# Handing over the two ends of a layer-norm stage: an earlier table load, a shared copy, an addition by channels

### What does this kernel compute?

```python
z = einsum('bikc,bkjc->bijc', p2, z12) + einsum('bikc,bjkc->bjic', p3, z13)
z = sigmoid(_lin(r, g5_w, g5_b)) * _lin(_ln(z, ln5_w, ln5_b), l5_w, l5_b)
z = elu(z)
x = x + transpose(z, (0, 3, 1, 2))
t = x.reshape(1, 32 * 128, 128)          # rows
t = t + ffn(_ln_t(t))                    # top 2 of 8 experts, 128 -> 512 -> 128
```

### What was edited?

The preload of the table for Ln and Exp moves from behind the last einsum copy on ScalarE to the first einsum chunk. The last einsum copy is split: two channels on ScalarE, and two, which TensorE now writes to bank 3, on VectorE. For chunk 7 the minimum with zero moves from VectorE to ScalarE, as Relu of the negated value, and the Exp after it negates again. GpSimd adds only chunks 0 to 5 to x. VectorE adds chunks 6 and 7 together, in four instructions of eight channels and 32 j; TensorE's transposes of x wait for the channels that they read, while the statistics wait for all four.

```diff
         def elu_exp(act, n):
+            if n == 7:
+                act.wait_ge(s["u5"], 8)
+                act.activation(um[:, n % 2, :], sig5[:, 16 * n:16 * n + 16, :].rearrange("p j c -> p (j c)"), ACT.Relu,
+                               scale=-1.0).then_inc(s["um5"], 1)
             act.wait_ge(s["um5"], n + 1)
...
-            act.activation(ue[:, n % 2, :], um[:, n % 2, :], ACT.Exp).then_inc(s["ue5"], 1)
+            act.activation(ue[:, n % 2, :], um[:, n % 2, :], ACT.Exp, scale=-1.0 if n == 7 else 1.0)\
+                .then_inc(s["ue5"], 1)
...
-            for n in range(7):
+            for n in range(6):
                 x_add(pool, n)
...
-                        o = bank[4 + n % 4][:, v * P:(v + 1) * P]
+                        o = bank[3 if c >= C - 2 else 4 + n % 4][:, v * P:(v + 1) * P]
...
                     pe.wait_ge(s["einc"], 8)
+                    pe.wait_ge(s["tzd"], 5)
...
-                pe.wait_ge(s["x2"], 8)
+                pe.wait_ge(s["x2"], 7 + n // 2)
...
             def z_copy(n):
                 act.wait_ge(s["ein"], n + 1)
-                act.activation(Zt[:, :, 4 * n:4 * n + 4].rearrange("p j c -> p c j"),
-                               bank[4 + n % 4][:, :].rearrange("p (c j) -> p c j", c=4), ACT.Copy).then_inc(s["einc"], 1)
+                w = 2 if n == 7 else 4
+                act.activation(Zt[:, :, 4 * n:4 * n + w].rearrange("p j c -> p c j"),
+                               bank[4 + n % 4][:, 0:w * P].rearrange("p (c j) -> p c j", c=w), ACT.Copy)\
+                    .then_inc(s["einc"], 1)
...
                     tz_copy(n + 2)
+                if n == 0:
+                    act.preload_act_table_set("natural_log_exp_and_others")
                 if n >= 0:
                     z_copy(n)
...
-            act.preload_act_table_set("natural_log_exp_and_others")
...
+            dve.wait_ge(s["ein"], 8)
+            dve.tensor_copy(Zt[:, :, C - 2:C].rearrange("p j c -> p c j"),
+                            bank[3][:, 2 * P:4 * P].rearrange("p (c j) -> p c j", c=2)).then_inc(s["tzd"], 1)
...
-                dve.wait_ge(s["u5"], n + 1)
-                dve.tensor_scalar(um[:, n % 2, :], U, 0.0, None, ALU.min).then_inc(s["um5"], 1)
+                if n < 7:
+                    dve.wait_ge(s["u5"], n + 1)
+                    dve.tensor_scalar(um[:, n % 2, :], U, 0.0, None, ALU.min).then_inc(s["um5"], 1)
...
-            x_add(dve, 7)
-
-            dve.wait_ge(s["x2"], 8)
+            dve.wait_ge(s["x2"], 6)
+            dve.wait_ge(s["y5"], 8)
+            for q in range(4):
+                c = slice(8 * q, 8 * q + 8)
+                dve.tensor_tensor(X[:, c, 96:P], X[:, c, 96:P], sig5[:, 96:P, c].rearrange("p j c -> p c j"), ALU.add)\
+                    .then_inc(s["x2"], 1)
+
+            dve.wait_ge(s["x2"], 10)
             for c in range(C):
                 dve.bn_stats(bn[:, c, :], X[:, c, :]).then_inc(s["tbn"], 1)
```

More of the change, by code:

```diff
@@ L341, in _ @@
             sp.wait_ge(s["p_set"], 1)
-            sp.wait_ge(s["x2"], 8)
+            sp.wait_ge(s["x2"], 10)
             sp.dma_start(xrows.ap()[0:C * P, :].rearrange("(i c) w -> i (c w)", c=C),
```

### What does the profiler show before the change?

The page is one execution under the profiler, slowest core; times in us unless marked ns, Lnnn a source line. Parts: engine busy times, 40 slices in busy tenths (PEclk is TensorE's granted clock), DMA queues, the critical chain, the costliest instruction groups (busy, mean ns, idle before and its releaser), DMA issues.

```text
span 379.6 us, 7033 instructions
## 1 busy us (share of the span) xinstructions
PE 314.5 (83%) x2133; PEld 261.6 (69%) x2133; DVE 242.9 (64%) x637; ACT 220.6 (58%) x394; POOL 160.0 (42%) x165
## 2 busy tenths in 40 slices
PE   6999899899897998840549999888882999999990
PEld 4444786677697565420439998777772899999980
DVE  4688737459810368979817887566551588788870
ACT  1789759659756697330327886565650455555540
POOL 3350072810000034710067777777773255555451
PEclk9999999999999999995559999999997999999995
DMA  8850492000001920000512222222223333333110
GB/s 248 277 231 9 131 342 77 0 0 3 2 2 38 336 70 0 1 2 1 235 45 60 86 76 81 74 74 74 71 85 100 107 99 106 103 102 105 48 35 0
DMA packets 21085, 33.52 MB, mean 88 GB/s; under 512 B 5094, under 2 KB 14987, under 8 KB 20410
## 3 DMA queue, kind: packets, MB, share of 16 engines
q1 hardware_dynamic: 16282, 23.99, 20.2%
q0 software_dynamic: 4256, 9.08, 8.0%
q10 hardware_dynamic: 512, 0.00, 0.1%
HBM read 19.14 MB, written 14.99 MB: 90 GB/s over the span
## 4 chain that ended last, share of the span: by engine, by line
PE 55%; DVE 17%; POOL 9%; issue 8%; ACT 6%; DMA 3%; POOLq 0%; DVEq 0%; ACTq 0%; SPq 0%
PE bank L699 14%; PE bank L708 13%; POOL brows L443 5%; DVE Z L1028 5%; POOL ZA L435 4%; PE bank L533 4%; PE bank L476 3%; PE bank L511 2%; DMA ZA<-xrows,idx 2%; PE bank L610 2%; PE bank L609 2%; PE bank L630 2%; PE bank L692 2%; DVE ZA L197 2%; PE bank L637 2%
## 5 line engine op out<-in xcount | busy, mean ns | idle before, releaser
L699 PE MATMUL bank<-xgT,p2T 128*128 128x128 f32 x608 | 85.3, 285 | 4.8 <-ACT p2T L876 4.5
L708 PE MATMUL bank<-Z,p2T 128*128 x608 | 81.7, 277 | 2.0 <-ACT p2T L870 2.0
L699 PEld LDWEIGHTS bank<-xgT,p2T 128*128 128x128 f32 x608 | 76.6, 198 | 8.6 <-issue 8.3
L870 ACT ACTIVATE p2T<-p2T 128x512 f32<-128x512 f32 x76 | 47.6, 626 | 51.0 <-DVE p2T L1220 51.0
L708 PEld LDWEIGHTS bank<-Z,p2T 128*128 128x128 f32 x608 | 74.1, 192 | 2.7 <-issue 2.5
L1220 DVE TENSOR_TENSOR p2T<-bank,b1T 128x512 f32<-128x512 f32 x76 | 52.5, 691 | 25.8 <-PE bank L699 21.1
L448 POOL DMA_INDIRECT out<-ZA x38 | 37.3, 982 | 47.1 <-DVE ZA L1235 42.7
L435 POOL DMA_INDIRECT ZA<-xrows,idx x38 | 37.3, 982 | 32.6 <-DVE idx L1206 21.4
L876 ACT ACTIVATE p2T<-Z 128x512 f32 x76 | 46.6, 614 | 0.0
L443 POOL DMA_INDIRECT brows<-ZA x38 | 38.2, 1005 | 11.6 <-issue 10.1
L226 POOL TENSOR_TENSOR XR<-XR,ZA 128x512 f32<-128x512 f32 x7 | 10.7, 1532 | 67.7 <-DVE ZA L221 67.7
(11 more groups left out here) (214 smaller groups left out, 499.0 us busy)
## 6 DMA issues: line engine op xcount, KB each, us to landing
brows<-blank SPq DMA_DIRECT2D x1, 5016.0 KB
ZA<-brows SPq DMA_DIRECT2D x38, 132.0 KB, 2.2
Z<-in_z SPq DMA_DIRECT2D x4, 1024.0 KB, 9.0
xrows<-XR SPq DMA_DIRECT2D x1, 2176.0 KB, 6.6
Z<-in_w SPq DMA_DIRECT2D x1, 2048.0 KB, 9.6
ZA<-xrows,idx POOLq DMA_INDIRECT x38, 2.6
brows<-ZA POOLq DMA_INDIRECT x38, 2.5
out<-ZA POOLq DMA_INDIRECT x38, 2.4
```

Source lines behind the costliest of these rows:

```text
L699: mm = pe.matmul(bank[2 + n % 2][:, k * P:(k + 1) * P], w1t[:, n % 2, k * P:(k + 1) * P], xgT[:, n % 2, :], start=True, stop=True)
L708: mm = pe.matmul(bank[6 + n % 2][:, 0:P], hg[:, n % 2, k * P:(k + 1) * P], w2s[:, bass.ds(e * F + k * P, P)], start=(k == 0), stop=(k == K ...
L870: act.activation(hg[:, n % 2, :], hs[:, n % 2, :], ACT.Gelu).then_inc(s["fge"], 1)
```

### How long did it take before?

| | |
|---|---|
| time, median of 3 runs | 381.84 us |
| profiled execution, span from first to last instruction | 379.6 us |
| TensorE matmul busy | 314.5 us (83%) |
| VectorE busy | 242.9 us (64%) |
| ScalarE busy | 220.6 us (58%) |
| GpSimd busy | 160.0 us (42%) |
| mean granted TensorE clock | 0.939 of full speed |

### What was expected?

One dependent chain through the last norm stage, set by TensorE's order at both ends, was taken as the bound: 1.0 us at the start plus 1.1 at the end gave 2.1 us, 379.7 us, range 378.8 to 380.9.

### Did it help?

Run time went down by 0.79%.

The changed kernel takes 379.60 us (median of 6 runs, 378.44 to 380.12) against 382.06 us for the kernel before (6 runs, 381.42 to 384.27). The ratio is 0.9921, 95% interval 0.9903 to 0.9938: 0.6 to 1.0% faster. The span of the profiled execution fell from 379.6 to 377.1 us.

What follows compares the result with a forecast made beforehand.

Steps and rivals of the forecast that it cites:

- the entry's term: Start of the last norm stage: moved table load frees about 0.6 us, halved copy another 0.4; stage starts 1.0 us earlier.
- Exit, forecast 1.1: End of the stage: x ready 2.9 us earlier, but filler matmuls end only 1.12 us before the transposes; gain 1.1 us.
- The Relu in place of the minimum: End of the stage: with the filler matmuls in front of TensorE's transposes, it buys nothing on this path.
- The collision of VectorE's last ELU add with GpSimd's addition to x: End of the stage: without the collision the last ELU add should take some 0.7 us, 1.37 us less.
- GpSimd's iota as the way to no gain: End of the stage: if the 4.18 us iota held VectorE, x would be ready no earlier, 381.9 us; slower 0.03.
- The statistics of the rows: After all four additions, some 2.2 us: start 1.3 us earlier, hidden behind transposes and logits; if they bind, 380.5 us.

Runs made afterwards that it cites:

- second comparison: Both kernels, no edit, profiled and timed once more: the kernel before 382.23 us (10 runs), the changed one 379.20 us (4 runs), ratio 0.9927.

### Why the prediction held, and where its steps were off

**The cause.** The stage from the last einsum copy to the first routing reduction became 2.26 us shorter, 46.83 to 44.57 us, and a second profile of each kernel gave 46.83 and 44.56. It is two separate gains at TensorE's two hand-overs: 0.85 us at the entry, where ScalarE's table load no longer stands between the copy and the first stage copy, and 1.40 us at the exit, where TensorE no longer waits for VectorE's addition behind its filler matmuls. With the entry's edits alone (the early load and the shared copy) the stage was 0.87 us shorter; with the exit's alone (the Relu and the addition by channels) the stretch behind the filler was 9.53 us instead of 10.93. The prediction had 1.0 + 1.1 = 2.1 us and 379.7 us; measured were 379.60 us and, in a second comparison, 379.20 us. The two gains and what bounds them were right. That the time came within 0.1 us of the forecast is partly luck: the entry's term was too large and the exit's too small, and the time went down by 2.46 us from a kernel before that took 382.06 us in this comparison.

**Entry, forecast 1.0, measured 0.85 us: two terms too small.** The step was: behind half a copy of some 0.6 us come four transposes of 0.66, and the rest of the copy's 1.02 us and the load's 1.28 is gained. The half copy took 0.68 us against 1.02 for the whole, so halving its elements saved a third. And 0.13 us lie between the copy's end (120.69) and the transposes (120.82), which the sum left out; in the kernel before this hand-over took 0.05 us and lay beside the table load. So the shorter copy gave 0.34 us and the moved load 0.51. The load itself found its place in the einsum, though ScalarE's gap there (1.19 us before the first einsum copy) was a little shorter than the load: it put that copy 0.12 us behind its old place relative to the matmuls, and the second was on time. The Trainium skill, "ScalarE: Activation LUTs", section "What ACT_TABLE_LOAD costs", gives 1283 ns for the load and about 1380 ns of drain for each switch to a different set. The trace agrees on the load (1.28 us) and not on the drain: ScalarE began the load 0.02 us after the copy ahead of it, and its next instruction 0.01 us after the load, in both places.

**Exit, forecast 1.1, measured 1.40 us: the right bound, with a term left out.** The prediction said that the filler, and not x, would set the start of the transposes. With four filler matmuls instead of six TensorE did wait for x, 0.61 us, and the first reduction came 0.88 us earlier, in a kernel of 378.15 us: the filler was the bound. What was missed is what follows. From the transposes' start after a wait to ScalarE's copy of them it was 0.70 us (0.69 to 0.70 in four profiles); directly behind the filler it was 0.47 us from the filler's modelled end, in four profiles too. That is 0.23 us, and 0.05 for the hand-over from VectorE's addition, more than the forecast of 1.12. Why the transposes deliver sooner behind other matmuls is not shown.

**The Relu in place of the minimum, forecast to buy nothing: held.** With the minimum put back on VectorE the additions to x started 0.52 us later, the stage took 44.58 us against 44.57, and the time was 379.24 us.

**The collision of VectorE's last ELU add with GpSimd's addition to x: the step failed without cost.** The prediction had it gone, so that the last ELU add would save 1.37 us. That is what happened without the Relu: with the minimum back on VectorE the last two ELU adds took 1.47 us together, against 2.81 before. With the Relu, VectorE reached them 1.27 us sooner, while GpSimd was still adding chunk 5 (from 150.51 for 1.52 us), and from 150.96 the pair took 2.22 us: the first of the two now took 1.62 us, as before the second had taken 2.04, where one alone takes 0.68. The saving was 0.59 us, and of the 1.27 us that the Relu frees 0.52 were left for the additions. It cost nothing because the channels that TensorE takes first still came over a microsecond ahead of the filler's end.

**GpSimd's iota as the way to no gain: it didn't happen.** The prediction had feared that the iota might hold VectorE as GpSimd's additions do. The Trainium skill, "SBUF — State Buffer", section "Who interferes with whom", states that a VectorE instruction with two SBUF inputs contends with a GpSimd instruction that reads SBUF and not with one that only writes it. The trace agrees: beside GpSimd's addition, which reads x, the two ELU adds took 2.22 us; beside the iota, which reads nothing, the same two took 1.47 us in the kernel with the minimum put back. The four additions to x ran inside the iota too, 0.60 us each.

**The statistics of the rows, forecast to start 1.3 us earlier and stay hidden: hidden they were.** They started 1.99 us earlier in the profile, 0.41 of which came from ahead of the stage, and ended before ScalarE was free for them. The Relu made 0.54 us of it: with the minimum put back on VectorE they started at 156.02 us instead of 155.48. Only with the filler cut to four did their end (163.66 us) meet that of the logits transposes (163.59).

**What stays open.** The timed gains, 2.46 us in one comparison and 3.17 in the other, are larger than the 2.26 us of the stage. Two things are in reach of the difference.

The first is when the stage begins. In the eight profiles the last einsum copy began anywhere from 119.36 to 120.42 us. None of this comes from the change: from TensorE's first einsum transposes to that copy it was 18.51 us in all eight, with the early table load and without, so the scatter lies ahead of every edit.

The second is TensorE's clock. In the profile of the kernel with the exit's edits alone it ran at 0.50, the 1.2 GHz level, from 123 to 126 us, behind the entry as it was before the change, and the stretch from the first stage copy to the filler took 29.75 us instead of 28.25. Five profiles with the early table load and two of the kernel before show no fall there. Of its ten timed runs the four with a mean granted clock of 0.940 took 379.78 to 380.51 us and the six below that 380.75 to 381.74. The runs of the kernel before point the same way without showing the place. On the chip of the second comparison 14 of 23 runs of the kernel before had a mean clock below 0.938, and their median was 382.6 us; that of the other 9 was 381.66. The changed kernel's runs at 0.938 or more took 379.21 us (three runs), 2.45 us less than those 9, and its one run below took 379.19. On the other chip the two groups of the kernel before overlap, with medians of 381.77 and 382.03 us. So in the second comparison the gain beyond some 2.5 us goes with runs of the kernel before at a lower mean clock; that they lose it at the entry was not shown.

### What carries over to other kernels?

Where two engines hand over, look for the one with something already queued: a wait shortens only until the filler, or whatever stands next in the queue, ends, and edits beyond that (here the Relu) buy nothing. Put a table load into a stretch in which its engine idles, and expect the gain to be the load less what it was hiding, here 0.51 us of 1.28. When an instruction that collided is moved, look for what it meets in its new place.

### What was not expected of the hardware?

- TensorE lost its clock once behind a table load between two stages: with the load behind the last einsum copy it was busy 0.67 us of the three microseconds from the start of that copy, and then the granted clock went from 1.00 to 0.50 in one profile, and what followed in the stage took 1.50 us more; in two others with the load there and the same 0.67 us it stayed at 1.00.
- Transposes queued behind other matmuls gave ScalarE its first bank 0.47 us after the modelled end of those, and 0.70 us after their own start where TensorE had waited.
- A ScalarE copy with scattered writes took 0.68 us for 256 elements per partition and 1.02 for 512.
